# Attention and quantised feed-forward on one core: the 64 heads written out in place of loops over groups of four

**Profile.** How to read it: one execution, slowest core, us unless ns; L and a number is a source line. 1 busy time by engine, 2 the same in 40 slices (tenths; PEclk the granted TensorE clock), 3 DMA queues, 4 the chain that set the end, 5 groups by cost and what they waited for, 6 DMA issues and landing times.

```text
span 2841.2 us, 76474 instructions
## 1 busy us (share of the span) xinstructions
PE 2732.1 (96%) x26052; PEld 868.0 (31%) x26052; DVE 2543.1 (90%) x2634; ACT 2340.7 (82%) x4424; POOL 733.7 (26%) x1218
## 2 busy tenths in 40 slices
PE   7998999999999999999999999999999999999998
PEld 4551222322222322232232223223232223323223
DVE  7769999999999989899898989999899989999871
ACT  3331999989999989899888988889888988988895
POOL 1001222212223213322233223322332233313341
PEclk9995999999999999999999999999999999999999
DMA  5781011111111111111111111111111111111301
GB/s 182 217 240 45 25 37 40 39 39 39 33 31 43 47 50 43 40 47 50 44 39 45 50 42 41 49 47 50 33 48 47 50 34 47 47 51 45 80 17 53
DMA packets 169100, 159.59 MB, mean 56 GB/s; under 512 B 43483, under 2 KB 143195, under 8 KB 168279
## 3 DMA queue, kind: packets, MB, share of 16 engines
q1 hardware_dynamic: 168759, 154.88, 19.3%
HBM read 102.89 MB, written 51.23 MB: 54 GB/s over the span
## 4 chain that ended last, share of the span: by engine, by line
PE 83%; DVE 8%; issue 4%; ACT 3%; SPq 1%; DMA 0%; ACTq 0%; DVEq 0%; POOLq 0%
PE ps_o L767 37%; PE ps_s L781 34%; DVE maxes L1030 7%; PE ps_s L714 3%; PE ps_m L740 3%; ACT probs L662 2%; PE ps_s L785 2%; PE ps_s L815 2%; PE ps_m L722 1%; SPq L349 1%; PE ps_s L806 0%; PE ps_m L853 0%; PE ps_s L748 0%; PE ps_m L687 0%; ACT o_raw L645 0%
## 5 line engine op out<-in xcount | busy, mean ns | idle before, releaser
L1030 DVE TENSOR_REDUCE maxes<-ps_m 128x1 f32<-128x1024 f32 x2048 | 2356.7, 1212 | 153.4 <-PE ps_m L740 145.3
L662 ACT ACTIVATE probs<-ps_s 128x512 f32<-128x512 f32 x4096 | 2209.1, 595 | 278.1 <-PE ps_s L781 229.5
L781 PE MATMUL ps_s<-qop,kop 50*128 50x512 f16 x4096 | 1269.1, 385 | 61.9 <-issue 38.1
L767 PE MATMUL ps_o<-probs,vop 128*32 128x256 f32 x16384 | 1309.2, 394 | 0.0
L740 PE MATMUL ps_m<-kop,qop 48*128 48x512 f16 x4096 | 1285.7, 390 | 15.1 <-DVE maxes L1030 10.9
L781 PEld LDWEIGHTS ps_s<-qop,kop 50*128 50x128 f16 x4096 | 301.5, 93 | 947.9 <-ACT probs L662 826.6
L767 PEld LDWEIGHTS ps_o<-probs,vop 128*32 128x32 f32 x16384 | 332.0, 108 | 721.6 <-issue 431.2
L508 POOL TENSOR_SCALAR shift_unit<-negmax 128x16 f32<-128x16 f32 x64 | 13.1, 204 | 1723.2 <-DVE negmax L1035 1723.2
L740 PEld LDWEIGHTS ps_m<-kop,qop 48*128 48x128 f16 x4096 | 297.0, 94 | 90.6 <-DVE maxes L1030 86.2
L714 PE MATMUL ps_s<-xT,wqk 128*128 128x512 f32 x256 | 117.8, 607 | 7.7 <-DVE split L993 5.0
L618 ACT ACTIVATE split<-ps_s,qk_scale 128x512 f16<-128x512 f32 x64 | 43.9, 686 | 74.3 <-PE ps_s L714 69.9
(11 more groups left out here) (108 smaller groups left out, 957.5 us busy)
## 6 DMA issues: line engine op xcount, KB each, us to landing
qop<-parts SPq DMA_DIRECT2D x384, 64.0 KB, 2.2
kop<-parts SPq DMA_DIRECT2D x384, 64.0 KB, 2.2
parts<-split SPq DMA_DIRECT2D x64, 256.0 KB, 3.5
values<-vbuf SPq DMA_DIRECT2D x16, 1024.0 KB, 5.8
vop<-values SPq DMA_DIRECT2D x64, 256.0 KB, 2.7
x_in<-x SPq DMA_DIRECT2D x16, 512.0 KB, 6.5
f_x<-x SPq DMA_DIRECT2D x64, 128.0 KB, 2.1
attn<-o_raw SPq DMA_DIRECT2D x252, 32.0 KB, 1.7
```

Source lines behind the costliest of these rows:

```text
L662: act.activation(probs[:, t % SLOTS, j], ps_s[:, RING["score", t, j][0]], ACT.Exp, scale=SCALE).then_inc(s_pr, 1)
L767: mm = pe.matmul(ps_o[32 * j:32 * j + VE, cols], vop[:, s, t], probs[:, t % SLOTS, j, cols], start=(t == 0 and half == 0), stop=(t == KB - ...
L781: pe.matmul(ps_s[:, RING["score", t, j][0]], kop[0:KS, u, t * P:(t + 1) * P], qop[0:KS, u, j * QC:(j + 1) * QC], start=True, stop=True).th ...
L1030: dve.tensor_reduce(maxes[:, par, tile, p:p + 1], ps_m[:, p], AX.XY, ALU.max).then_inc(s_mx, 1)
```

**Starting point.**

| what | value |
|---|---|
| time, median of 3 runs (lowest to highest) | 2848.68 us (2847.15 to 2851.0) |
| profiled execution: time, span | 2843.0 us, 2841.2 us |
| instructions in the span | 76474 |
| busy: PE (TensorE matmul) | 2732.1 us, 96% |
| busy: DVE (VectorE) | 2543.1 us, 90% |
| busy: ACT (ScalarE) | 2340.7 us, 82% |
| busy: POOL (GpSimd) | 733.7 us, 26% |
| mean granted TensorE clock | 0.978 |

**Computes.**

```python
def reference(L0_attn_x, L0_attn_w_q, L0_attn_w_k, L0_attn_w_v, L0_attn_w_o, L0_ffn_weight, L0_ffn_bias, L0_ffn_delta_w, L0_ffn_delta_act):
    def _L0_attn_ref(x, w_q, w_k, w_v, w_o):
        ...
        scores = jnp.einsum('bqhd,bkhd->bhqk', q, k) * scale
        weights = jax.nn.softmax(scores, axis=-1)
        out = jnp.einsum('bhqk,bkhd->bqhd', weights, v)
        concat = out.reshape(B, S, D_MODEL)
        return concat @ w_o.T

    def _L0_ffn_ref(x, weight, bias, delta_w, delta_act):
        ...
        x_q = mxfp4_pseudo_quant(x, delta_act)
        w_q = mxfp4_pseudo_quant(weight, delta_w.reshape(-1, 1))
        return jnp.einsum('bsd,od->bso', x_q, w_q) + bias
    x = L0_attn_x
    xn = _layernorm(x, axis=-1)
    x = x + _L0_attn_ref(xn, L0_attn_w_q, L0_attn_w_k, L0_attn_w_v, L0_attn_w_o) + _L0_ffn_ref(xn, L0_ffn_weight, L0_ffn_bias, L0_ffn_delta_w, L0_ffn_delta_act)
    return x
```

**Change tried.**

`all_heads` loses its two loops. Python now unrolls all 16 groups of four heads for each of the five engines (TensorE, VectorE, ScalarE, GpSimd, and SyncE with its DMAs), so that group numbers, semaphore values and DRAM addresses are constants everywhere. The body of a head is unchanged.

```diff
             def loop(eng):
-                for u in range(SLOTS):
-                    body(0, u, False, False)
-                with eng.Fori(1, H // SLOTS - 1) as i:
+                for i in range(NG // SLOTS):
                     for u in range(SLOTS):
-                        body(i, u, False, False)
-                for u in range(SLOTS):
-                    body(H // SLOTS - 1, u, False, False)
-                with eng.Fori(H // SLOTS, NG // SLOTS - 1) as i:
-                    for u in range(SLOTS):
-                        body(i, u, True, False)
-                for u in range(SLOTS):
-                    body(NG // SLOTS - 1, u, True, True)
+                        body(i, u, i >= H // SLOTS, i == NG // SLOTS - 1)
             return loop
```

**After the run.** The kernel now needs 2.2% less time.

The kernel takes 2783.32 us (median of four runs, 2783.23 to 2784.21) against 2847.91 us before, a ratio of 0.9778 with a 95% interval of 0.9758 to 0.9797. The prediction said 2786 us, 2774 to 2804.

What follows compares the result with a forecast made beforehand. TensorE, busy 96% of the span, was taken to bound the main stage. From 2847.91 us, 63.4 us for eleven back-edges and 1.3 us for last iterations came off (-64.7 us), 2 us was kept back: 2786 us, range 2774 to 2804.

Steps and rivals of the forecast that it cites:

- The term for the turns and the loop heads: Main stage's two loops: 5.76 us saved per iteration with a back-edge, eleven of them, plus 1.3 us; -64.7 us in all.
- The written-out program fetches no more code.: Instruction queues: code already fetched once per pass, 62 bytes per executed instruction, so a longer program should fetch no more.
- TensorE's stream stops where the loops turn.: Main stage: TensorE idle for "issue" 12 times, 38.1 us; eleven at back-edges, one of 6.2 us in the last group.
- Stops that move elsewhere: Written-out kernel, place not named: 2 us of the gain kept back for stops that reappear elsewhere.
- The rival, straight code running dry where transfers are dense: Unrolled groups: two heads 9.26 us longer in each of 13 groups, 241 us, kernel at 3025 us; slower 0.06.

**Why the prediction was right.**

**Main cause.** The change took away eleven turns of long loops (a turn is the jump from the end of a loop's body back to its start), at which TensorE, which sets the pace (96% of the span busy), stood still, with a packet of its code moving at the start of each stop, and then ran at the lower clock. In the traces the eleven heads with a turn became 56.9 us shorter in all, 5.2 us each, out of 61.1 us by which the span fell. With the loops put back on TensorE alone the kernel took 2836.23 us, 53 us above the written-out 2783.32, and all eleven stops were back.

**The term for the turns and the loop heads.** The prediction priced an iteration by comparing nine of them with a written-out head of the same trace, 5.76 us times eleven, plus 1.3 us for the last passes: 64.7 us. The two traces give 56.9 us at turns and 6.6 us in the other heads of the loops, 63.5 us. That comparison needed no theory of a turn: it took in the stop, the slow stretch after it and the small price per head. From the eleven stops alone, 31.9 us (the 38.1 in the list of waits less the twelfth, which stayed), the sum would have been half of that. The last microseconds of the agreement are chance: the trace that was read took 2843.0 us, 5.7 below the median that the sum was taken from, and its span fell by 61.1 us where the medians fell by 64.6.

**What a turn consists of.** With TensorE alone looped a turn cost 4.7 us: 2.9 us of standing still, and the rest by the granted clock, which fell to 0.53, near 1.2 of 2.4 GHz, for some 3 us after the stop. At one of the eleven turns the clock stayed at 1.00, and there the head grew by 2.87 us for a stop of 2.67. It is not the branch as such: ten loops of four passes with a one-instruction body, thirty turns, cost 0.96 us a loop. What differs is the way back. At each of the eleven stops a packet of TensorE's code starts within 0.2 us of the stop's start and takes 0.9 to 1.4 us, and TensorE goes on 1.7 to 1.9 us after it has ended, so the length of the stop follows the fetch; what the time after the packet is spent on is not shown. The queue that moves TensorE's instructions carried 203 packets with TensorE written out and 234 with it looped. An estimate divides the 31: the loops add 4,258 executed instructions, at 63 bytes 0.27 MB or 16 packets, and the other 15 are a little over one per turn. The Trainium skill, "Advanced Engine Details and Errata", section "Control Flow Timing", gives about 108 ns for a compare-and-branch; the short loops, at no more than 320 ns a turn with their register and semaphore work, don't contradict that, while the long ones, at 2.9 us of stop, are far beyond it, and the measurement decides. The Trainium skill, "Advanced Engine Details and Errata", section "ISA Cache", has lines of 16 KB; the packets of TensorE's queue, 3.83 MB in 234, are 16.4 KB each, which agrees, while those of the other instruction queue, 0.88 MB in 107, are 8.2 KB.

**"The written-out program fetches no more code."** Right in the sum, not engine by engine. The instruction queues moved 4.71 MB for 76,474 executed instructions before and 4.03 MB for 63,935 after, 62 and 63 bytes each. The prediction took 62 bytes to mean that code was fetched once per pass, without saying how long an instruction is; the written-out kernel, in which each head's code runs once, bears it out with 63. For TensorE and ScalarE it holds: their loops moved more code than the same work written out (234 packets for 203, 133 for 86). For VectorE, GpSimd and SyncE it does not: with their loops put back alone, 4,847 more instructions were executed and 26 packets fewer moved, so part of their loop code was kept between passes. Writing these three out fetched more; the register instructions that fell away on all engines made the total less.

**"TensorE's stream stops where the loops turn."** Right, but not the whole of it. ScalarE, 82% busy, turns too. With ScalarE's loops alone the kernel took 2803.24 us, about 20 us above the written-out one, and 22.5 us lie at its turns. In the kernel before little of this was to be seen: looped TensorE adds 53.5 us to the span, the other four 32.0, all five only 61.1. That fits turns that fall together (in the stop of 3.17 us at the 23rd head ScalarE too stood idle, for 3.25 us), but what part of its idle time was its own turn is not shown. Writing out TensorE alone would have brought 36 us of the 65 (2850.05 to 2813.84 us). VectorE, GpSimd and SyncE cost 1.5 us in the heads with a turn, no more than in others, and 7.3 us in the heads between them, which is where the 6.6 us of the other heads came from.

**"Stops that move elsewhere", 2 us held back.** The only stop for "issue" of the written-out program, in the last group, grew: its head took 50.95 us instead of 48.12, 2.8 us given back.

**The rival, straight code running dry where transfers are dense.** It fell. From the first head that stores an output tile up to the one stop, every written-out head took 38.86 to 38.88 us, without one stop for instructions. The stop in the last group isn't that either. In each head SyncE loads 8 KB of shift rows, which TensorE's scores need, and in the last group it also loads 3 MB early for the tail, the work behind the last head. When the load of the shift rows was moved ahead of the 3 MB, the stop left its place and came back one head later, where the store of the sums (the softmax denominators) now stood behind the 3 MB, and the time stayed at 2782.53 us. The Trainium skill, "DMA: Bandwidth & Descriptors", section "Queues, rings and completion order", says that descriptors of a ring are consumed in ring order; this trace fits, with the load that waits for that store issued 13.8 us after it, for 3.6 us one head earlier, though no run tells the order of a ring from a share of the bandwidth.

**What to carry to other kernels.**

Where a loop on the busiest engine has a long body, read the price of its turn from the trace: an iteration with a turn, less the same work written out, not the idle time alone. Write out the engine that sets the pace, and then look at the others, or the next one's turns appear as soon as the first one's are gone. The busy share did not tell which: ScalarE at 82% cost 22.5 us at its turns, VectorE at 90%, looped with GpSimd and SyncE, nothing beyond its price in every head. The packets of the instruction queues did, looped against written out: more of them for TensorE and ScalarE, fewer for the other three. A loop that has its code fetched on every pass anyway loses nothing by being written out.

**What was not expected of the hardware.**

A turn on an engine that is busy 82% of the span is not free. ScalarE paused 1.7 to 2.2 us at a turn, and TensorE, with some scores already written ahead, waited 1.26 to 1.75 us. What follows differs. At the same head, after 1.33 us, with four engines looped, the granted clock was 0.69 and 0.52 in the next two windows (1.33 and 2.70 us long) and the head took 42.27 us; after 1.26 us, with ScalarE alone looped, it stayed at 1.00 and the head took 40.46. In the windows below the stop comes first; the columns are us, then busy us of PE, PEld, DVE, ACT and POOL with their instructions, granted clock, DMA share, GB/s.

```profile
1196.30:1197.67 1.37, 0.04 (x2) 0.00 (x1) 0.60 (x1) 0.65 (x2) 0.00 (x0) 1.00 0.04 9
1197.67:1199.00 1.33, 1.33 (x12) 0.37 (x14) 0.87 (x1) 1.33 (x3) 0.00 (x0) 0.69 0.00 0
1199.00:1201.70 2.70, 2.70 (x22) 0.63 (x22) 1.58 (x2) 1.17 (x3) 0.00 (x0) 0.52 0.00 0
```

```profile
1194.40:1196.30 1.90, 0.64 (x12) 0.10 (x4) 1.20 (x2) 0.66 (x2) 0.00 (x0) 1.00 0.18 58
1196.30:1198.00 1.70, 1.70 (x22) 0.62 (x26) 1.25 (x2) 1.70 (x4) 0.00 (x0) 1.00 0.00 0
```

The length of the wait alone does not decide: with four engines looped, a wait of 1.66 us at a later turn left the clock at 1.00. What does was not tried.
